# A sparse graph-attention layer: adjacency search on VectorE against search by TensorE on a bf16 copy, with another layout of the gathered rows

## The diff under test

- ScalarE's pass over the adjacency now writes 0 and 1 in bf16 into `bits`, beside the sum. For each tile TensorE adds up eight blocks of 512 columns into one bank, each block with a diagonal weight of 512 x 2^k, and a column number below them (`search`). VectorE takes the eight largest numbers of every 128 columns (`cells`), splits off the highest power of two twice, and ranks the largest 16 (`rank`), which are decoded to column numbers (`decode`). FIND_INDEX8 is gone.
- The first five entries of a row are gathered to the row's own partition (`cols[:, r, 0..4]`). Entries six to sixteen of all rows of a tile are packed in one chunk of 128 slots (`extra_places`, `pick_extra`, `extra_index`). So 24 indirect DMAs are issued for a group of four tiles, in place of 20.
- Scores are products and sums on VectorE for a whole group, not on TensorE; the softmax is over 16 numbers of a row; the values are weighted on VectorE, and TensorE adds them with identity weights, N = 512.
- The second attention matrices are folded into one product on x's side, so the table holds tanh(neigh @ Wn1 + bn1). x stays in SBUF after one load. Four whole adjacency tiles have buffers, as before.
- In the first eight steps four tiles of adjacency are read, one every second step, where before all eight steps searched one. Then groups are worked in one loop of all engines, two groups ahead with the search.

```diff
+            def search(t):                       # TensorE
+                b = t % 2
+                pe.wait_ge(adj_read, t + 1)
+                if t >= 2:
+                    pe.wait_ge(cells_kept, SEG * (t - 1))
+                nc.tensor.matmul(psS[b][:], ones16[:], colcode[:], start=True, stop=False)
+                for k in range(NK):
+                    last = nc.tensor.matmul(psS[b][:], bitdiag[:, k, :], bits[b][:, k * CELL:(k + 1) * CELL],
+                                            start=False, stop=k == NK - 1)
+                last.then_inc(searched, 1)
...
+            def mix(g):                          # TensorE
...
+                for j in range(J):
+                    nc.tensor.matmul(psMix, ident[:], cols[b][:, :, j, 0:DO], start=j == 0, stop=False)
+                pe.wait_ge(xweighted, g + 1)
+                for r in range(R):
+                    last = nc.tensor.matmul(psMix[:, r, :], pickT[b][:, r, :], cols[b][:, r, J, 0:DO],
+                                            start=False, stop=r == R - 1)
...
+            def read_adj(t):                     # ScalarE
...
+                nc.scalar.activation(bits[t % 2][:], adjt[t % NA][:], ACT.Relu,
+                                     accum_out=adjsum[:, t:t + 1]).then_inc(adj_read, 1)
...
+            def gather(g):                       # GpSimd
+                b = g % 2
+                pool.wait_ge(index_ready, g + 1)
+                if g >= 2:
+                    pool.wait_ge(mixed, g - 1)
+                for r in range(R):
+                    for j in range(J):
+                        nc.gpsimd.indirect_dma_start(cols[b][:, r, j, :], None, table[:, :],
...
+                pool.wait_ge(xindex_ready, g + 1)
+                for r in range(R):
+                    nc.gpsimd.indirect_dma_start(cols[b][:, r, J, :], None, table[:, :],
...
-            def find(g, r, q):                   # VectorE
...
-                nc.vector.max_index(found[:, r, 8 * q:8 * q + 8], ones_i[:], adjt[r][:, q, :]).then_inc(quarter_found, 1)
...
+            def cells(t):                        # VectorE
...
+                for s in range(SEG):
+                    w = CELL // SEG
+                    nc.vector.max(cand[:, r, 8 * s:8 * s + 8], psS[t % 2][:, s * w:(s + 1) * w]).then_inc(cells_kept, 1)
...
+            def rank(g):
...
+                for r in range(R):
+                    nc.vector.max(code[:, r, 0:8], cand[:, r, :]).then_inc(ranked, 1)
+                for r in range(R):
+                    dve.wait_ge(ranked, 2 * R * g + r + 1)
+                    nc.vector.match_replace(cand2[:, r, :], code[:, r, 0:8], cand[:, r, :], -1.0).then_inc(replaced, 1)
+                for r in range(R):
+                    dve.wait_ge(replaced, R * g + r + 1)
+                    nc.vector.max(code[:, r, 8:16], cand2[:, r, :]).then_inc(ranked, 1)
...
+            def weigh_own(g):
...
+                own = cols[b][:, :, 0:J, 0:DO]
+                nc.vector.tensor_tensor(own, own, pnorm[:, :, 0:J].unsqueeze(3).to_broadcast([P, R, J, DO]),
+                                        ALU.mult).then_inc(weighted, 1)
...
+            for i in range(-1, G):               # VectorE's order
+                f = i + 2
+                if exists(f):
+                    cells(R * f)
+                    copy_T1(G + f)
+                if exists(i):
+                    own_scores(i)
+                if exists(i + 1):
+                    extra_places(i + 1)
+                if exists(i):
+                    softmax_in(i)
+                if exists(f):
+                    cells(R * f + 1)
+                if exists(i):
+                    softmax_out(i)
+                    weigh_own(i)
+                if exists(f):
+                    left_half(f)
+                if exists(i):
+                    weigh_extra(i)
+                if exists(i + 1):
+                    extra_index(i + 1)
+                if exists(f):
+                    cells(R * f + 2)
+                if exists(i + 1):
+                    extra_rows(i + 1)
+                if exists(i):
+                    result(i)
+                if exists(f):
+                    keep_q(f)
+                    cells(R * f + 3)
+                    rank(f)
+                    decode(f)
...
+            for i in range(-1, G):               # TensorE's order
+                f = i + 2
+                if exists(f):
+                    search(R * f)
+                    turn_x(f)
+                if exists(i + 1):
+                    place_extra(i + 1)
+                if exists(i):
+                    spread_scores(i)
+                if exists(f):
+                    search(R * f + 1)
+                    wide_x(f)
+                if exists(i):
+                    give_back(i)
+                if exists(i + 1):
+                    pick_extra(i + 1)
+                if exists(f):
+                    search(R * f + 2)
+                    turn_tx(f)
+                if exists(i):
+                    mix(i)
+                if exists(f):
+                    make_q(f)
+                    search(R * f + 3)
```

More of the change, by code:

```diff
@@ L35, in preln_gnn @@
     EPS = 1e-5
[L37 to L43, removed]
+    CELL = 512
+    NK = M // CELL
+    SEG = 4
+    NC = SEG * 8
+    NCAND = 3 * NC
+    RANKS = 16
+    J = 5
+    X = RANKS - J
+    EXPBITS = 0x7F800000
+    ROWBASE = (127 + 9) * 512
     NONE = 8192
-    assert N == M and KD == 2
+    PKX, PKS, PKR, PKQ = 0, X, X + 1, X + 2
+    PKW = X + 2 + H
+    assert N == M and KD == 2 and CELL * NK == M and NK == 8
     x_v = x.rearrange("(g p r) d -> g p r d", p=P, r=R)
@@ L88, in preln_gnn @@
-        b1 = {s: sb(f"b1{s}", [H, 1]) for s in "nx"}
-        b2x = sb("b2x", [H, 1])
[L90 to L95, removed]
+        colno = sb("colno", [P, P], f16)
+        rowno = sb("rowno", [P, P], f16)
+        colid = sb("colid", [P, 1])
+        negslot = sb("negslot", [P, X])
+        nowhere = sb("nowhere", [P, RANKS])
+        unused = sb("unused", [P, RANKS])
@@ L96, in preln_gnn @@
+        halfneg = sb("halfneg", [P, R])
+        wide_w = {s: sb(f"wide_w{s}", [P, KD, TW]) for s in "nx"}
+        bias_n = sb("bias_n", [P, TW])
+        bias_x = sb("bias_x", [1, TW])
+        w2x = sb("w2x", [H, H])
+        w2n = sb("w2n", [H, H])
+        b2x = sb("b2x", [H, 1])
+        w2xT = sb("w2xT", [H, R, H])
+        w2nT = sb("w2nT", [H, H + 1])
+        qw = sb("qw", [P, R, H + 1])
+        qb = sb("qb", [1, R, H + 1])
+        NR = 3
         hgrp = sb("hgrp", [P, R, D])
+        rows = [sb(f"rows{b}", [P, R, D]) for b in range(NR - 1)] + [hgrp]
@@ L107, in preln_gnn @@
[L107 to L145, removed]
+        meanvar = sb("meanvar", [P, NT, 2])
@@ new lines, in preln_gnn @@
+        vareps = sb("vareps", [P, NT])
+        rstd = sb("rstd", [P, NT])
+        shift = sb("shift", [P, NT])
+        hid = sb("hid", [P, R, H])
+        tx = sb("tx", [P, R * H])
+        txT = sb("txT", [R * H, P])
+        pk = sb("pk", [P, NT, PKW + 1])
+        NA = 4
+        adjt = [sb(f"adjt{b}", [P, M], i32) for b in range(NA)]
+        bits = [sb(f"bits{b}", [P, M], bf16) for b in range(2)]
+        adjsum = sb("adjsum", [P, NT])
+        cand = sb("cand", [P, R, NCAND])
+        cand2 = sb("cand2", [P, R, NCAND])
@@ new lines, in preln_gnn @@
+        topbits = sb("topbits", [P, R, NC], i32)
+        code = sb("code", [P, R, RANKS])
+        codebits = sb("codebits", [P, R, RANKS], i32)
+        codeband = sb("codeband", [P, R, RANKS], i32)
+        codelow = sb("codelow", [P, R, RANKS], i32)
+        coden = sb("coden", [P, R, RANKS], i32)
+        place = sb("place", [P, R, RANKS])
+        away = sb("away", [P, R, RANKS])
+        taken = sb("taken", [P, R, RANKS])
+        unmask = [sb(f"unmask{b}", [P, R, RANKS]) for b in range(2)]
@@ new lines, in preln_gnn @@
+        index = [sb(f"index{b}", [P, R, RANKS], u32) for b in range(2)]
+        count = sb("count", [P, NT])
+        extra = sb("extra", [P, R], bf16)
+        ends = sb("ends", [P, NT])
+        passed = sb("passed", [P, R, P], f16)
+        pick = [sb(f"pick{b}", [P, R, P]) for b in range(2)]
+        vsum = pick[1]
+        pickT = [sb("pickT0", [P, R, P]), tab[1][:].rearrange("p r w -> p (r w)")[:, 0:R * P].rearrange("p (r w) -> p r w", r=R)]
+        got = sb("got", [P, R, PKW])
+        slot = sb("slot", [P, R, X])
@@ L146, in preln_gnn @@
+        score = sb("score", [P, R, RANKS])
+        leak = sb("leak", [P, R, RANKS])
+        masked_s = sb("masked_s", [P, R, RANKS])
+        smax = sb("smax", [P, R])
+        prob = sb("prob", [P, R, RANKS])
+        zsum = sb("zsum", [P, R])
+        zinv = sb("zinv", [P, R])
+        pnorm = sb("pnorm", [P, R, RANKS])
+        backx = sb("backx", [P, R, X])
+        xprob = sb("xprob", [P, R])
         bad = sb("bad", [P, 2, NT])
@@ L148, in preln_gnn @@
         flag = sb("flag", [1, 1], i32)
[L151 to L159, removed]
```

(154 more changed lines are left out.)

1223 lines of the change are left out of this document (502 added, 721 removed).

## What the kernel has to compute

```python
# x (4096,256), adj (4096,4096) int32 of 0 and 1 with chance 1/1024 of a 1 (about 4 in a row), neigh (4096,256)
h = relu(layernorm(x))                            # no scale or shift
neib_att = tanh(neigh @ Wn1 + bn1) @ Wn2 + bn2    # (4096,32)
value    = neigh @ Wv + bv                        # (4096,128)
x_att    = tanh(h @ Wx1 + bx1) @ Wx2 + bx2        # (4096,32)
ws = leaky_relu(x_att @ neib_att.T, 0.01)
ws = softmax(where(adj > 0, ws, -9e15), axis=1)
out = x + concat([h @ Wfx + bfx, ws @ value], axis=1)
```

## Baseline

| | |
|---|---|
| median of three runs | 395.15 us (392.24 to 395.6) |
| profiled execution, span | 393.8 us |
| PE / DVE / ACT / POOL busy | 301.4 / 295.7 / 261.9 / 204.8 us |
| FIND_INDEX8 on VectorE | 128 times, 156.4 us |
| indirect DMAs on GpSimd | 160 times, 160.2 us |
| DMA, whole span | 96.53 MB, mean 245 GB/s |
| DMA in 0 to 50 / 150 to 200 / 300 to 350 us | 353 / 290 / 118 GB/s |
| chain that ended last | PE 20%, issue 16%, DVE 8%, DMA 7%, POOL 6%, ACT 5% |

### One profiled run, no edit

How to read it: one execution, slowest core, us unless ns; L and a number is a source line. 1 busy time by engine, 2 the same in 40 slices (tenths; PEclk the granted TensorE clock), 3 DMA queues, 4 the chain that set the end, 5 groups by cost and what they waited for, 6 DMA issues and landing times.

```text
span 393.8 us, 7450 instructions
## 1 busy us (share of the span) xinstructions
PE 301.4 (77%) x1932; PEld 195.4 (50%) x1948; DVE 295.7 (75%) x1019; ACT 261.9 (66%) x394; POOL 204.8 (52%) x238
## 2 busy tenths in 40 slices
PE   1797978386967886987876887698698688697973
PEld 1355746234435452554644565365375454465653
DVE  1099897759999997699898788489889988654220
ACT  1287765278888884688779578379679589444441
POOL 4452131412332377467666656757747577777700
PEclk9999899585997898598799689889779699998976
DMA  5999999979999989689849838617857632322301
GB/s 152 366 413 413 414 417 413 414 265 335 310 364 384 323 284 318 203 266 349 300 142 340 321 117 278 247 37 264 297 212 220 190 79 51 78 59 47 85 3 32
DMA packets 44039, 96.53 MB, mean 245 GB/s; under 512 B 6297, under 2 KB 22408, under 8 KB 44002
## 3 DMA queue, kind: packets, MB, share of 16 engines
q1 hardware_dynamic: 27104, 71.79, 49.2%
q0 software_dynamic: 8832, 14.89, 12.6%
q10 hardware_dynamic: 8066, 9.44, 7.0%
HBM read 91.19 MB, written 6.82 MB: 249 GB/s over the span
## 4 chain that ended last, share of the span: by engine, by line
PE 20%; issue 16%; DVE 8%; DMA 7%; POOL 6%; ACT 5%; ACTq 1%; POOLq 1%; DVEq 1%
PE bankF L722 7%; DMA shared<-table,index 7%; POOL shared L524 6%; PE bankB L705 5%; DVE found L1026 3%; ACT sink L829 3%; PE bankA L693 2%; DVE hit L1134 2%; PE bankC L713 2%; ACT probT L895 1%; ACTq L910 1%; PE bankB L704 1%; PE bankB L703 1%; PE bankD L681 1%; DVE prob L1153 1%
## 5 line engine op out<-in xcount | busy, mean ns | idle before, releaser
L524 POOL DMA_INDIRECT shared<-table,index x160 | 160.2, 1001 | 76.8 <-issue 43.4
L1026 DVE FIND_INDEX8 found<-ones_i,adjt 128x8 uint32<-128x1032 int32 x128 | 156.4, 1226 | 0.0
L829 ACT ACTIVATE sink<-adjt 128x2048 bf16<-128x2048 int32 x64 | 121.4, 1897 | 2.4 <-DMA adjt<-adj 1.7
L722 PE MATMUL bankF<-shared,probT 128*128 128x128 f32 x320 | 52.6, 322 | 10.7 <-ACT probT L895 10.7
L705 PE MATMUL bankB<-colsT,xat 32*128 32x128 f32 (+1 forms) x128 | 55.9, 519 | 0.0
L1153 DVE CUSTOM_DVE_ANT_0 prob<-bankB,shared 128x640 f32<-128x640 f32 x32 | 26.3, 820 | 38.6 <-ACT shared L881 38.5
L722 PEld LDWEIGHTS bankF<-shared,probT 128*128 128x128 f32 x320 | 46.9, 228 | 16.5 <-ACT probT L895 16.2
L881 ACT ACTIVATE shared<-bankB 128x640 f32<-128x640 f32 x32 | 22.4, 699 | 37.3 <-PE bankB L705 37.3
L693 PE MATMUL bankA<-ident,shared 128*32 128x128 f32 x160 | 27.5, 312 | 14.6 <-DMA shared<-table,index 14.6
L874 ACT ACTIVATE colsT<-bankA 32x640 f32<-32x640 f32 x32 | 21.9, 685 | 18.4 <-PE bankA L693 18.3
L895 ACT ACTIVATE probT<-bankC 128x640 f32<-128x640 f32 x32 | 22.4, 700 | 14.1 <-PE bankC L713 13.6
(11 more groups left out here) (118 smaller groups left out, 537.3 us busy)
## 6 DMA issues: line engine op xcount, KB each, us to landing
adjt<-adj SPq DMA_DIRECT2D x32, 2048.0 KB, 9.7
rows<-L_gnn_neigh POOLq DMA_DIRECT2D x8, 512.0 KB, 7.3
rows<-x ACTq DMA_DIRECT2D x8, 512.0 KB, 5.6
table<-tab ACTq DMA_DIRECT2D x8, 320.0 KB, 6.8
shared<-table,index POOLq DMA_INDIRECT x160
out<-left ACTq DMA_DIRECT2D x8, 256.0 KB, 6.1
xright<-x SPq DMA_DIRECT2D x8, 256.0 KB, 9.6
out<-xright SPq DMA_DIRECT2D x8, 256.0 KB, 6.1
```

The lines of the kernel that those rows point to most:

```text
L524: nc.gpsimd.indirect_dma_start(cols[r][:, c, :], None, table[:, :], bass.IndirectOffsetOnAxis(ap=index[r][:, c:c + 1], axis=0), bounds_che ...
L722: last = nc.tensor.matmul(psOut, probT[:, c * P:(c + 1) * P], cols[r][:, c, 0:DO], start=c == 0, stop=c == C - 1)
L829: nc.scalar.activation(sink[:], adjt[r][:, 2 * half:2 * half + 2, 0:QW], ACT.Relu, accum_out=adjsum[:, R * g + r, half:half + 1]).then_inc ...
L1026: nc.vector.max_index(found[:, r, 8 * q:8 * q + 8], ones_i[:], adjt[r][:, q, :]).then_inc(quarter_found, 1)
```

## A guess before measuring

Two close limits: back-to-back gathers (344 us) and VectorE-TensorE hand-overs, where 72 us tables, 22 us first round, 216 us for six rounds and 40 us for the last two groups and store give 350 us; range 318 to 382 us.

## Timing with the edit

The kernel now needs 6.1% more time.

The changed kernel takes 424.5 us (median of four runs, 416.4 to 432.5) where the kernel before takes 394.0 us. The ratio is 1.061, with a 95% interval of 1.051 to 1.071: slower, where 350 us were forecast. Executions of one kernel fall into faster and slower ones, the slower at a lower granted TensorE clock; where an interval stands with a ratio, the ratio is taken over the fast ones alone, and medians are over all.

A forecast was written before the change was run, and what follows sets the result against it.

The forecast's parts named there:

- tables up to 72 us: First stage, before the rounds: making the tables was put at 72 us in the 350 us sum.
- a first round of 22 us: The first group's round after the tables, put at 22 us in the 350 us sum.
- six rounds of 36 us: Full rounds: about 24 us of TensorE's and 12 us of VectorE's list end to end, 216 us for six.
- 40 us for the last two groups: End of the kernel: the last two groups and the store, put at 40 us.
- The forecast's other sum, 344 us: Gather limit: gathering back to back from near 75 us ends at 326 us; last softmax, mix and store add 18 us.
- the forecast's own term for the gathers: GpSimd's 24 gathers a group, 1.00 us plus 0.31 us issue each: 31 us a group, 251 us in all.
- The start of gathering, 75 us: Without the finds, the table is stored by about 65 us and gathering begins near 75 us.
- The searches: Nine added N=512 matmuls a tile on TensorE, up to 417 ns each: 3 to 3.8 us a tile, 12 to 15 us a group.
- The strongest way to the other side: Small VectorE operations wait in fixed order: rounds of 44 us, about 398 us in all; slower by over 1% had 0.08.

## Afterwards

### Why the prediction was wrong

The prediction said 350 us, and faster either way: tables up to 72 us, a first round of 22 us, six rounds of 36 us, and 40 us for the last two groups. The profiled execution gives the same four terms: the first spreading of scores at 128.6 us in place of 94 us, six rounds of 38.3 us each to 358.4 us (229.8 in place of 216 us), and 56.1 us in place of 40 us. The misses are 34.6, 13.8 and 16.1 us, together the 64.5 us between 350 and 414.5 us.

The largest term missed is thus the start, gathering 17 us late and a first round 15 us too long, and not the rounds. The forecast's other sum, 344 us, had the gathers run back to back for 251 us from 75 us on, with 18 us behind them. They began at 91.9 us, took 297.6 us and had 25 us behind them.

**The main cause.** Gathering is held by two things of about the same length, GpSimd's own list and the round of VectorE and TensorE, and the change made both long. On GpSimd, the stretch from the first gather to the end of the last grew from 236.8 to 297.6 us. Of these 60.8 us, 41.8 us are the 32 gathers more, 18 us are gathers that took longer than 1.00 us, most of them beside the weighting of the own values on VectorE, and 5 us are work for x's normalisation; GpSimd waited 4 us less (24 in place of 28 us). That outweighs the 45.5 us by which gathering starts earlier. Even without a wait a round cannot be shorter than 33 to 34 us with 24 gathers.

A shorter list on GpSimd does not give this back, because of the second part. In a round VectorE and TensorE work in turn, so TensorE waits, and behind the wait its clock is for a while at 1.2 GHz; the round gets long and GpSimd in turn waits for indices. The same list of TensorE, from the spreading of scores to the end of the mix, took 18.8 us at full clock and 28.3 us behind a wait of 2.2 us. With TensorE kept busy by 17 useless f32 matmuls in each round, the kernel took 405.3 us in place of 424.5 us (ratio to the kernel before 1.025, not 1.061): over half of the loss was gone. With 15 such matmuls and 160 gathers (the fifth entry of each row left out) it took 395.7 us, level with the kernel before. With 160 gathers alone it took 416.7 us (401.8 to 424.4), and GpSimd's waits in its stretch grew from 24 to 72 us. With 12 useless matmuls alone, which left waits of 1.5 to 2.2 us, the ratio stayed at 1.0625. The two waits feed each other: a wait for gathered rows lowers TensorE's clock, the long round that follows delays the next indices, and what is saved on one side is waited for on the other. The Trainium skill, TensorE: Matmul & The Clock Gate, section "HAM oscillation — how this bites in real kernels", describes a matmul loop that waits for its operands in each step and so begins each step at the lower clock; the granted clock of 0.50 that began inside waits of 5.35 and 10.02 us agrees. How long it then stayed low, 10 and 31 us, is far more than in the case described there, and the measurement decides.

**The direction failed at the comparison, not at the list of work.** What the change removes from VectorE was right: 156.4 us of FIND_INDEX8 are gone. The tables are done 9 us earlier, and gathering starts 45.5 us earlier. But the forecast treated this as a gain in itself. The profile of the kernel before showed 160 gathers of 1.3 us, 209 us, in a stretch of 236.8 us: nearly gather-bound. Given 32 gathers more, the kernel before took 419.6 us in place of 395.2 us. The forecast should have compared the two lists of gathers, 209 and 251 us, and seen that 42 of the 45 us were already spent.

**The first round was put at 22 us and took 36.7 us** (91.9 to 128.6 us). Its 24 gathers alone take 31 us. This contradicted the forecast's own term for the gathers. Behind them the rows had to land beside adjacency loads: the last of the own gathers started at 117.0 us and VectorE went on 9.5 us later. With four gathers of own entries the first spreading came at 128.6 us all the same, since now the further entries' rows landed 10.4 us after their start.

**The start of gathering, 75 us, was 91.9 us.** The last table store came at 75.3 us in place of 65 us. The forecast had FIND_INDEX8 pace the tables, from 33 of them in 90 us. But these filled only 42 of the 90 us on VectorE, while the DMA engines were 92% busy, and with all of them gone the last store moved by 9 us alone. In the changed kernel TensorE waited 25 us in this stage for loads of the neighbours, three times for 8 to 9 us, with the DMA engines 89% busy up to 80 us. So the loads are the likelier pace; no run tested it. The indices followed at 90.7 us, behind the x part of the first group, the search and the ranking.

**The round of 36 us was close in size and wrong in kind.** 31.3 us for a group's gathers was right (0.30 us and 1.00 us, as read). Missing were 1.4 to 2.4 us in which the weighting on VectorE holds GpSimd up, and the clock. The searches were not among them: at 3 to 3.8 us a tile ("up to 417 ns" a matmul, which was the mean of a row) they were priced high, and kept TensorE busy for 88.6 us in all, 2.8 us a tile. The fall behind a wait of TensorE was left out of the reasoning altogether, though the page of before showed slices of 5 and 6 in the clock. The strongest way to the other side had been named as rounds of 44 us, with 8% for slower. It came about in part: two of the seven rounds took over 41 us. But the clock and the gathers made them so, and even its 398 us fall short of 424.5 us.

**The last two groups, 40 us, were 56.1 us.** A whole list of 24 gathers (33.9 us from spreading to spreading) still had to pass for the last group, and 22 us followed its spreading, with the mix at 1.2 GHz: 7.6 us for the five identity matmuls in place of 4.5 us.

**What was settled and what was not.** That 17 filling matmuls a round speed the kernel up is measured, and so is that the stretched gathers are caused by the two SBUF inputs: with one input of the weighting in PSUM they were gone. That alone brought nothing (ratio 1.068 beside 1.061); whether it would with the clock kept up was not run. Not settled is how much of the early rounds' length is the landing of rows beside adjacency loads, and how much the order in which x's moments stand ahead of the gathers. No run kept 192 gathers at a clock near 1.0 in every round. With 15 filling matmuls and 160 gathers 375 us were expected, and 395.7 us came.

### What to carry to other kernels

Before pricing what a change removes, write down for each engine the list that it cannot shorten (here gathers times 1.3 us) for both kernels, and compare these lists from the moment they can start. Where two engines work in turn in a fixed order, price the round with TensorE at 1.2 GHz for much of the list behind a wait (here 18.8 us became 28.3 us), and look whether a third engine's list is about as long as the round: then shortening one of the two gives little alone. Busy time that falls on every engine but one says nothing of the time as long as that one's list and its waits are not priced.

### What the runs showed of the hardware

- A VectorE tensor_tensor of 128x2560 f32 with both inputs in SBUF (2.83 us) held up an indirect DMA on GpSimd that started 0.6 us later, until after its end (3.10 us in place of 1.00 us). With one input in PSUM it took 2.82 us, and gathers beside it took 1.00 us. The Trainium skill, SBUF — State Buffer, section "Who interferes with whom", says that a VectorE instruction with two SBUF inputs contends with a GpSimd instruction that reads SBUF; the two traces agree.
- Behind waits of TensorE of only 1.47 us the granted clock stayed at 0.50 for about 20 us, and was 0.74 on the mean of the round, although matmuls ran up to the wait and without a gap behind it (with 12 filling matmuls a round and 160 gathers). In the changed kernel it fell during a wait of 5.35 us and was back at 1.00 within 6 us of its end; around a wait of 10.02 us it stayed at 0.50 for 31 us. So how long it stays at 1.2 GHz did not follow the length of the wait. The times of one kernel also spread widely here (416 to 432 us, and 385 to 410 us with 15 filling matmuls and 160 gathers).
- The rows of a group's last gather were taken up by VectorE 2.5 us after its start with little other traffic (55 GB/s), and 6.5 to 10.4 us after it while adjacency was loaded.
